# Moving the sums of the expert rows into the stage that follows, tile groups at a time

## Chip, core and metric

One core of one Trainium2 chip runs the whole program. The metric is the device time in microseconds (us), median of 3 runs.

## What is computed

The program runs six blocks over x, 2048 rows of 256 float32 numbers: an expert block, causal attention, an expert block, a LoRA block, latent attention (MLA), a LoRA block. Cut to what matters here:

```python
x = x + 0.5 * moe(layernorm(x))        # 16 experts, the best 2 per row
x = x + attention(layernorm(x))        # 16 heads, masked scores are 0, not left out
x = x + 0.5 * moe(layernorm(x))
x = x + 0.5 * lora(layernorm(x))       # base product + 8 gated adapters of rank 16
x = x + mla(layernorm(x))
x = x + 0.5 * lora(layernorm(x))

def moe(x):
    top_vals, top_ids = top_k(x @ router_w, 2)
    combine = scatter(softmax(top_vals), top_ids)
    return sum(combine[:, e:e+1] * (silu(x @ W1[e]) @ W2[e]) for e in range(16))
```

## The kernel before

x stays in SBUF as 16 tiles of 128 rows (`g.X[:, t, :]`). Each block is a stage with its own instruction block; at its end all engines meet at a barrier, and SP then gives every new semaphore a credit (L117) for which the first instructions of a stage wait. Every engine runs its list in the written order.

**Expert stage** (`moe_stage`, L176). Rows are normalized, routed and scattered by POOL's indirect DMAs (L531) into slots sorted by expert; 48 slot tiles go through W1, SiLU and W2; ACT stores each result tile to `slots_out` in DRAM (L435). When all are stored, POOL gathers two rows per row of x (L540 and L541, two indirect DMAs per tile, 32 in all). For every two tiles DVE adds both, times their gates, to X (L397, L401) and takes the statistics (`bn_stats`, L406), in `Fori` loops with register-indexed operands. From tile 8 on, POOL waits before a gather until DVE has added the tile that holds the buffer.

**Attention stage** (`attention_stage`, L545). A prologue aggregates statistics of all 16 tiles (L129), takes square root (ACT, L135) and reciprocal (DVE, L140), then normalizes the 8 tiles of the first sequence one by one (L146, two buffers); PE transposes (L759), ACT copies (L943), and after each four tiles PE projects queries and keys (L784). ACT keeps their high part (L957), DVE makes the low part (L1059), SP places both in 12 DMAs (L669) in QT and KT, once POOL has filled these with constants (L678, L679). PE makes the values (L765), POOL sums them over later tiles (L690), PE turns these into rows (`later_values`, L773, L776), and then come the rough scores (L799) that DVE reduces to maxima (L1069, L1071), and the first true scores (L820). After that a loop of 8 groups of 24 slots runs, with the second sequence's rows as filler.

**LoRA stage** (`lora_stage`, L1152). All 16 tiles are normalized, transposed (L1232), copied and multiplied with adapter and router weights (L1224); DVE routes eight tiles (`routed(0)`, L1349 to L1372) and the other eight (`routed(1)`). Between, PE does base products (L1242) and the products that fold the MLA weights (L1256, L1264), whose copies precede `exps(1)` in ACT's list. SP loads this stage's and the MLA weights at its start (L1183 to L1193).

## Time and profile before

| | us |
|---|---|
| median of 3 runs | 2453.71 (2453.22 to 2461.1) |
| the profiled execution, its own time | 2456.94 |
| its span, first to last instruction | 2455.0 |
| from the first gather to the attention stage's first instruction | 311.20 to 372.20 |
| from there to the first rough score | 372.20 to 416.72 |
| from the first rough score to the first true score | 416.72 to 440.70 |
| from the second gather phase's start to the LoRA stage's first instruction | 1117.16 to 1175.57 |
| from there to the first update of X by the LoRA stage | 1175.57 to 1216.75 |

PE is busy for 82% of the span, DVE for 53%. Times below count from the span's first instruction.

### The profile page before, as it was taken

The page shows a single profiled execution, that of the slowest core. Times are in us where ns is not written, and L with a number is a line of the kernel's source. Part 1 is how long each engine was busy: PE and PEld are TensorE (multiplying, and loading weights), DVE is VectorE, ACT ScalarE, POOL GpSimd, SP SyncE. Part 2 cuts the span into 40 slices and gives each one's busy share as a digit, 9 for nine tenths or more (in the row PEclk, how much of TensorE's full clock was granted, in tenths as well). Part 3 has the DMA queues.
Part 4 walks back from the last instruction along what each step waited for, and adds up shares of the span by engine and source line. Part 5 has one row for each costly group of instructions (what it writes and reads, how often), then busy time and mean ns, then how long its engine had stood idle before and what let it go on. Part 6 is the DMA issues. An engine that isn't in the chain of part 4 may idle for free. (4 is left out here: it accounts for less than half of the span.)

```text
span 2455.0 us, 31084 instructions
## 1 busy us (share of the span) xinstructions
PE 2009.6 (82%) x8676; PEld 1240.3 (51%) x8677; DVE 1291.3 (53%) x2882; ACT 779.4 (32%) x1288; POOL 811.1 (33%) x624
## 2 busy tenths in 40 slices
PE   4499906888988739991568999999978999999986
PEld 4366604455544526660454555555536555555455
DVE  4222232677777432222655666666655666666525
ACT  1122203455545312220322333333421333333312
POOL 2200051122112320005202555555521555555631
PEclk9999956899999769995767999999989999999998
DMA  7311122132221541112213222222031222222101
GB/s 312 132 60 60 60 73 43 26 48 31 27 33 20 225 169 60 62 60 79 94 45 80 52 52 52 52 51 51 10 77 24 52 52 52 51 51 51 28 1 46
DMA packets 85575, 159.78 MB, mean 65 GB/s; under 512 B 14880, under 2 KB 49264, under 8 KB 83184
## 3 DMA queue, kind: packets, MB, share of 16 engines
q1 hardware_dynamic: 63216, 127.25, 19.9%
q0 software_dynamic: 6144, 16.79, 2.1%
q10 hardware_dynamic: 16128, 14.69, 1.7%
q8 instruction: 42, 0.69, 0.1%
q14 instruction: 45, 0.37, 0.1%
HBM read 69.34 MB, written 27.39 MB: 39 GB/s over the span
## 5 line engine op out<-in xcount | busy, mean ns | idle before, releaser
L1589 POOL TENSOR_TENSOR mla_PS<-mla_PS,mla_PT 128x1024 f32<-128x1024 f32 x192 | 458.3, 2387 | 237.5 <-ACT mla_PT L1865 235.0
L1997 DVE TENSOR_REDUCE mla_MXP<-PS 128x1 f32<-128x512 f32 x512 | 342.5, 688 | 228.7 <-PE PS L1668 223.8
L1865 ACT ACTIVATE mla_PT<-PS 128x1024 f32<-128x1024 f32 x256 | 262.6, 1026 | 391.2 <-PE PS L1687 390.8
L1696 PE MATMUL PS<-mla_PT,mla_CN 128*64 128x512 f32 x1024 | 276.6, 619 | 0.2
L1668 PE MATMUL PS<-mla_KH,mla_QH 113*128 113x512 f32 x512 | 212.6, 453 | 33.0 <-DVE mla_MXP L1997 17.9
L387 DVE COPY moe_HT<-PS 128x512 f32<-128x512 f32 x96 | 66.4, 692 | 320.5 <-PE PS L512 314.4
L1687 PE MATMUL PS<-mla_QH,mla_KH 113*128 113x512 f32 x512 | 212.6, 415 | 0.3 <-ACT mla_QH L1852 0.3
L1687 PE MATMUL PS<-mla_QL,mla_KH 113*128 113x512 f32 x512 | 203.8, 398 | 0.0
L1687 PE MATMUL PS<-mla_QH,mla_KL 113*128 113x512 f32 x512 | 202.6, 396 | 0.0
L1668 PEld LDWEIGHTS PS<-mla_KH,mla_QH 113*128 113x128 f32 x512 | 90.3, 192 | 197.5 <-DVE mla_MXP L1997 132.7
L540 POOL DMA_INDIRECT XN<-slots_out,moe_PO x32 | 31.7, 990 | 469.2 <-DMA slots_out<-moe_YS 459.8
L980 ACT ACTIVATE att_PT<-PS 128x1024 f32<-128x1024 f32 (+1 forms) x192 | 152.2, 812 | 106.7 <-PE PS L820 105.2
L506 PE MATMUL PS<-W,moe_ST 128*128 x384 | 178.1, 608 | 2.7 <-DVE moe_ST L382 2.7
L520 PE MATMUL PS<-moe_W,moe_HT 128*128 x768 | 173.7, 379 | 0.0
L1589 POOL TENSOR_TENSOR mla_PS<-mla_PT 128x1024 f32<-128x1024 f32 x32 | 76.3, 2385 | 271.2 <-ACT mla_PT L1865 271.2
L799 PE MATMUL PS<-att_KT,att_QT 128*128 128x512 f32 (+3 forms) x384 | 145.1, 422 | 21.5 <-DVE att_MX L1071 10.1
L1069 DVE CUSTOM_DVE_ANT_0 PS<-PS,att_SEEN 128x128 f32<-128x128 f32 (+3 forms) x256 | 122.7, 508 | 63.1 <-PE PS L799 61.1
L520 PEld LDWEIGHTS PS<-moe_W,moe_HT 128*128 128x128 f32 x768 | 142.2, 190 | 17.3
L2009 DVE RECIPROCAL PS<-PS 128x128 f32<-128x128 f32 x128 | 108.8, 918 | 69.6 <-PE PS L1703 69.6
L1687 PEld LDWEIGHTS PS<-mla_QH,mla_KH 113*128 113x128 f32 x512 | 97.3, 190 | 76.3 <-issue 30.7
L699 POOL TENSOR_SCALAR_AFFINE_SELECT att_PT<-att_PT 128x256 f32<-128x256 f32 x128 | 52.2, 409 | 250.0 <-ACT att_PT L980 249.9
L799 PEld LDWEIGHTS PS<-att_KT,att_QT 128*128 128x128 f32 x384 | 73.7, 207 | 99.8 <-DVE att_MX L1071 38.8
(271 smaller groups left out, 3175.4 us busy)
## 6 DMA issues: line engine op xcount, KB each, us to landing
W<-in_W_dram SPq DMA_DIRECT2D x8, 2048.0 KB
moe_W<-in_W_dram SPq DMA_DIRECT2D x8, 2048.0 KB
moe_XS<-slots_in SPq DMA_DIRECT2D x100, 128.0 KB, 2.0
slots_out<-moe_YS ACTq DMA_DIRECT2D x96, 128.0 KB, 1.7
mla_QH<-mla_SH SPq DMA_DIRECT2D x64, 128.0 KB, 2.4
mla_KH<-mla_SH SPq DMA_DIRECT2D x64, 128.0 KB, 2.4
mla_QL<-mla_SL SPq DMA_DIRECT2D x64, 128.0 KB, 2.4
mla_KL<-mla_SL SPq DMA_DIRECT2D x64, 128.0 KB, 2.4
```

The source lines that it names most:

```text
L506: ins = pe.matmul(bank(2 + u)[:, :], ST[:, u, k, :], g.W1[:, experts[u], k, :], start=(k == 0), stop=(k == KD - 1))
L520: ins = pe.matmul(bank(6 + u)[:, 0:D], HT[:, u, k, :], W2[:, experts[u], k, :], start=(k == 0), stop=(k == KF - 1))
L799: ins = pe.matmul(out[:, m, :], QT[:, H % 2, h, i * P:(i + 1) * P], KT[:, H % 2, h // 2, k0:k0 + w], start=(m == 0), stop=(m == len(hs) - 1))
L980: act.activation(PT[:, kk % 2, 2 * pair:2 * pair + 2, c0:HB], st_banks(s)[:, :, c0:HB], ACT.Exp, scale=SEQ ** -0.5).then_inc(s_p.handle, 1)
L1069: ins = dve.tensor_tensor_reduce(part, part, seen, 1.0, LEAST, ALU.mult, ALU.max, MX[:, q, c, h, t:t + 1])
L1589: pool.tensor_tensor(PS[:, :], PT[:, slot(0), :] if k == 1 else PS[:, :], PT[:, slot(k), :], ALU.add).then_inc(s_ps.handle, 1)
L1668: pe.matmul(bank(piece_bank(n))[:, :], QH[USED, buf, h, tile * P:(tile + 1) * P], KH[USED, buf, h, c * HB:(c + 1) * HB], start=True, stop= ...
L1687: ins = pe.matmul(bank(st_bank(s, h))[:, :], kk[USED, buf, h, ks], qq[USED, buf, h, qs], start=(n == 0), stop=(n == 2))
L1696: ins = pe.matmul(bank(6)[h * DKVL:(h + 1) * DKVL, :], CN[:, b, k, 0:DKVL], PT[:, slot(k), h * HB:(h + 1) * HB], start=(k == 0), stop=(k = ...
L1865: act.activation(PT[:, slot(k), :], banks(st_bank(s, 0), 2)[:, :], ACT.Exp, scale=MLA_SCALE).then_inc(s_p.handle, 1)
L1997: dve.tensor_reduce(MXP[:, n // NPC, c, h, t:t + 1], bank(piece_bank(n))[:, :], AX_X, ALU.max).then_inc(s_mx.handle, 1)
L2009: dve.reciprocal(bank(A)[:, cols], bank(A)[:, cols]).then_inc(s_rc.handle, 1)
```

## The change

The gathers, the two adds and the statistics leave the expert stage. A class `ExpertSums` holds them; its buffers are allocated in the stage that follows, and that stage calls its `gather` in POOL's list and its `add` in DVE's. The positions PO and gates GH become buffers of the whole program. The adds are written out, without loops and registers. Square root and reciprocal of the statistics are taken for four tiles at a time. In the attention stage ACT, no longer POOL, fills QT and KT with constants, and the first `later_values` stand behind the rough scores. In the LoRA stage the last four tiles are summed after `routed(0)`. The third and the other normalizations use the old helpers. Line numbers in rows of the changed program are its own.

```diff
+def part_sd_act(act, g, s_mv, s_sd, n):
+    tiles = slice(n * NT // NB4, (n + 1) * NT // NB4)
+    act.wait_ge(s_mv.handle, s_mv.at((n + 1) * NT // NB4))
+    act.activation(g.SD[:, tiles], g.MV[:, tiles, 1], ACT.Sqrt, bias=g.C[:, C_EPS:C_EPS + 1]).then_inc(s_sd.handle, 1)
+class ExpertSums:
+    def gather(self, pool, tiles):
+        pool.wait_ge(self.s_po.handle, self.s_po.at(1))
+        pool.wait_ge(self.s_yd.handle, self.s_yd.at(16 * NTILE))
+        for t in tiles:
+            if t >= NT // 2:
+                pool.wait_ge(s_second.handle, s_second.at(t - NT // 2 + 1))
+            s_ga = self.s_ga[t // self.PER]
+            pool.indirect_dma_start(self.Y1[:, t, :], None, g.YG, bass.IndirectOffsetOnAxis(g.PO[:, 0, t:t + 1], 0)).then_inc(s_ga.handle, 16)
+            pool.indirect_dma_start(self.Y2[:, t % (NT // 2), :], None, g.YG, bass.IndirectOffsetOnAxis(g.PO[:, 1, t:t + 1], 0)).then_inc(s_ga.handle, 16)
+    def add(self, dve, q, s_mv):
+        dve.wait_ge(self.s_ga[q].handle, self.s_ga[q].at(32 * self.PER))
+        for t in tiles:
+            dve.scalar_tensor_tensor(g.X[:, t, :], self.Y1[:, t, :], g.GH[:, 0, t:t + 1], g.X[:, t, :], ALU.mult, ALU.add).then_inc(self.s_first.handle, 1)
...
@@ attention_stage, gpsimd
-                pool.memset(f32(QT[:, 0, :, :]), 0.0).then_inc(s_fill.handle, 1)
-                pool.memset(f32(KT[:, 0, :, :]), -1.0).then_inc(s_fill.handle, 1)
+                expert.gather(pool, range(NT))
@@ attention_stage, tensor
+                rough_scores(0, range(NPC0))
+                max_rows(0, 0)
+                rough_scores(0, range(NPC0, begin[0]))
                 for t in range(TB):
...
                     later_values(t, bank(6 + t % 2))
                 free[0] = (s_lc, TB)
-                rough_scores(0, range(NPC0))
-                max_rows(0, 0)
-                rough_scores(0, range(NPC0, begin[0]))
@@ attention_stage, vector
-                norm_stats_dve(dve, g, s_mv)
-                norm_rs_dve(dve, g, s_sd, s_rs)
...
+                for half in range(2):
+                    summed(half)
+                    part_rs_dve(dve, g, s_sd, s_rs, half)
+                    for t in range(4 * half, 4 * half + 4):
...
+                summed(2)
                 low(0, 0, bank(4))
                 low(0, 1, bank(5))
+                summed(3)
+                for n in range(2, NB4):
+                    part_rs_dve(dve, g, s_sd, s_rs, n)
...
@@ lora_stage, vector
+                def rows(m):
+                    if sums:
+                        for q in range(2 * m, 2 * m + 2):
+                            sums.add(dve, q, s_mv)
+                        part_rs_dve(dve, g, s_sd, s_rs, m)
...
+                for m in range(1, 3 if sums else 4):
+                    rows(m)
...
                 routed(0)
+                if sums:
+                    rows(3)
```

DVE at the start of the attention stage, before: statistics of all tiles, then the first sequence's eight tiles.

```order
L129 BN_AGGR MV<-ST 128x2 [waits att_x_updated]
L129 BN_AGGR MV<-ST 128x2 x15
L140 RECIPROCAL RS<-SD 128x16 [waits norm_deviations]
L146 TENSOR_SCALAR att_XNS<-X,MV,RS 128x256 [waits norm_reciprocals]
L146 TENSOR_SCALAR att_XNS<-X,MV,RS 128x256
```

The same place in the changed program, from the second pair of tiles (q = 1) to the first row of the third; `moe_rows_gathered1` is the semaphore of that pair's gathers.

```order
L227 SCALAR_TENSOR_TENSOR X<-sums_Y,GH,X 128x256 [waits moe_rows_gathered1]
L227 SCALAR_TENSOR_TENSOR X<-sums_Y,GH,X 128x256
L230 SCALAR_TENSOR_TENSOR X<-sums_Y,GH,X 128x256 [waits moe_first_added] x2
L233 BN_STATS ST<-X 128x6 [waits moe_second_added] x2
L236 BN_AGGR MV<-ST 128x2 [waits moe_row_stats] x2
L154 RECIPROCAL RS<-SD 128x4 [waits norm_deviations]
L160 TENSOR_SCALAR att_XNS<-X,MV,RS 128x256 [waits norm_reciprocals]
L160 TENSOR_SCALAR att_XNS<-X,MV,RS 128x256
L160 TENSOR_SCALAR att_XNS<-X,MV,RS 128x256 [waits att_xnT_in_psum] x2
L227 SCALAR_TENSOR_TENSOR X<-sums_Y,GH,X 128x256 [waits moe_rows_gathered2]
```

Eight instructions per pair now stand in front of what the stage did first, and four tiles are normalized before the third pair.

DVE further on in the changed attention stage: the low parts (L1100) stand between the sixth and the seventh pair, and all of the eighth pair and two reciprocals stand ahead of the first maximum (L1110).

```order
L236 BN_AGGR MV<-ST 128x2 [waits moe_row_stats] x2
L1100 TENSOR_TENSOR att_SL<-PS,att_SH 128x512 [waits att_high_parts] x2
L227 SCALAR_TENSOR_TENSOR X<-sums_Y,GH,X 128x256 [waits moe_rows_gathered6]
...
L154 RECIPROCAL RS<-SD 128x4 [waits norm_deviations]
L154 RECIPROCAL RS<-SD 128x4 [waits norm_deviations,norm_reciprocals]
L1110 ISA PS,att_MX<-PS,att_SEEN 128x128 [waits att_filled_by_act,att_filled,att_rough_scores,att_masks,norm_reciprocals]
```

So the first maximum, which before waited for rough scores alone, now also stands behind the last gather.

DVE in the LoRA stage, before: all tiles, then `routed(0)`, whose first row is L1349.

```order
L140 RECIPROCAL RS<-SD 128x16 [waits norm_deviations]
L146 TENSOR_SCALAR lora_XN<-X,MV,RS 128x256 [waits norm_reciprocals]
L1337 TENSOR_SCALAR lora_HB<-lora_biases 128x256 [waits lora_weights]
L146 TENSOR_SCALAR lora_XN<-X,MV,RS 128x256 x3
L146 TENSOR_SCALAR lora_XN<-X,MV,RS 128x256 [waits lora_xnT_in_psum] x12
L1349 TENSOR_TENSOR lora_LG<-lora_ML,lora_biases 128x64 [waits lora_mids_copied]
```

In the changed program, the end of `routed(0)` and what follows it.

```order
L1435 TENSOR_TENSOR lora_GT<-lora_SH,lora_TS 128x64 [waits lora_routing_step]
L227 SCALAR_TENSOR_TENSOR X<-sums_Y,GH,X 128x256 [waits moe_rows_gathered6,lora_routing_step]
...
L227 SCALAR_TENSOR_TENSOR X<-sums_Y,GH,X 128x256 [waits moe_rows_gathered7]
...
L154 RECIPROCAL RS<-SD 128x4 [waits norm_deviations]
L160 TENSOR_SCALAR lora_XN<-X,MV,RS 128x256 [waits lora_xnT_in_psum,norm_reciprocals]
L160 TENSOR_SCALAR lora_XN<-X,MV,RS 128x256 [waits lora_xnT_in_psum] x3
```

The last four tiles moved from ahead of `routed(0)` to behind it.

## Rows read from the trace of the kernel before

**Rows 1.** Busy us (and instructions) of PE, PEld, DVE, ACT, POOL; PE's clock, DMA share, GB/s.
```profile
311.20:372.20 61.00, 0.00 (x0) 0.00 (x0) 22.37 (x48) 0.00 (x0) 30.96 (x32) 0.50 0.24 69
372.20:416.70 44.50, 28.15 (x86) 19.96 (x87) 6.63 (x30) 17.09 (x30) 9.80 (x9) 0.73 0.34 59
```

**Rows 2.** Timeline of the first gather phase: start, duration, instruction, idle time before it.
```profile
311.20 0.98 POOL L540 DMA_INDIRECT XN<-slots_out,moe_PO  x1 [230.56 <-DMA slots_out<-moe_YS]
...
317.98 0.98 DVE L397 SCALAR_TENSOR_TENSOR X<-XN,moe_GH,X  x2 [12.37 <-DMA moe_Y<-slots_out,moe_PO]
...
323.19 0.99 DVE L397 SCALAR_TENSOR_TENSOR X<-XN,moe_GH,X  x2 [1.69 <-DMA moe_Y<-slots_out,moe_PO]
...
348.84 0.48 DVE L401 SCALAR_TENSOR_TENSOR X<-moe_Y,moe_GH,X  x1 [5.04 <-issue]
...
350.85 0.94 POOL L541 DMA_INDIRECT moe_Y<-slots_out,moe_PO  x1 [0.30 <-issue]
...
368.86 0.95 DVE L406 BATCH_NORM_STATS2 ST<-X  x2
```

**Rows 3.** DVE's sequencer and engine at the second add, both gather phases: ns min/median/max.
```profile
L401 DVEq FUSED_REGOPS  x48: 2/93/711, 319.2 to 1173.7; - x48
```

**Rows 4.** Timeline of the second expert stage's scatters.
```profile
849.74 1.46 DVE L146 TENSOR_SCALAR XN<-X,MV,RS 128x256 f32<-128x256 f32 x4
850.15 0.96 POOL L531 DMA_INDIRECT slots_in<-XN,moe_PI  x1 [0.31 <-DVE XN L146]
...
862.34 0.37 ACT L415 COPY moe_XT<-PS 128x256 f32<-128x256 f32 x1 [8.05 <-remote]
...
864.08 1.28 ACT L420 ACT_TABLE_LOAD   x1
```

**Rows 5.** Timeline of the attention stage's prologue.
```profile
372.20 1.17 DVE L129 BATCH_NORM_AGGREGATE MV<-ST 128x2 f32<-128x6 f32 x16 [2.40 <-SPq L117]
...
375.37 0.73 DVE L146 TENSOR_SCALAR att_XNS<-X,MV,RS 128x256 f32<-128x256 f32 x2
...
379.78 3.38 PE L784 MATMUL PS<-att_XT,att_Wqk 128*128 128x512 f32 x4 [0.46 <-ACT att_XT L943]
...
389.56 1.29 DVE L1059 TENSOR_TENSOR att_SL<-PS,att_SH 128x512 fp32r<-128x512 f32 x2 [5.41 <-POOL att_KT L679]
...
396.62 0.59 SPq L669 DMA_DIRECT2D att_QT<-att_SL  x1
397.34 0.37 ACT L947 COPY att_VV<-PS 128x256 f32<-128x256 f32 x1 [1.33 <-PE PS L765]
...
407.44 1.19 PE L773 MATMUL PS<-att_VV,att_SLOW 128*128 128x256 f32 x2 [5.44 <-POOL att_VS L690]
...
416.72 0.74 PE L799 MATMUL PS<-att_KT,att_QT 128*128 128x128 f32 x4
...
440.70 1.05 PE L820 MATMUL PS<-att_QT,att_KT 128*128 128x512 f32 x2
```

**Rows 6.** DMA issues from 388 to 400 us: KB each, us from issue to landing.
```profile
q1 hardware_dynamic: 457, 1.28, 80.5%
att_QT<-att_SL SPq DMA_DIRECT2D x2, 128.0 KB, 7.2
```

**Rows 7.** Timeline of the LoRA stage.
```profile
1183.56 4.81 DVE L146 TENSOR_SCALAR lora_XN<-X,MV,RS 128x256 f32<-128x256 f32 x7
...
1194.18 0.74 DVE L1349 TENSOR_TENSOR lora_LG<-lora_ML,lora_biases 128x64 f32<-128x64 f32 x1
...
1199.59 3.62 PE L1242 MATMUL PS<-lora_Wbase,lora_XT 128*128 128x256 f32 x16
...
1200.95 0.90 DVE L1378 TENSOR_TENSOR lora_GM<-lora_ML,lora_GT 128x128 f32<-128x128 f32 x4
...
1211.53 0.22 DVE L1353 TENSOR_REDUCE lora_SM<-lora_EX 128x8 f32<-128x64 f32 x1 [9.03 <-ACT lora_EX L1290]
```

**Rows 8.** DMA queues from 1175 to 1215 us.
```profile
q1 hardware_dynamic: 1728, 5.69, 39.9%
```

More of the change, by code:

```diff
@@ L121, in norm_sems @@
 def norm_sems(g, turn):
-    return (g.sem("norm_" + n, each, turn) for n, each in (("stats", NT), ("deviations", 1), ("reciprocals", 1)))
+    return (g.sem("norm_" + n, each, turn) for n, each in (("stats", NT), ("deviations", NB4), ("reciprocals", NB4)))
 def norm_stats_dve(dve, g, s_mv):
@@ L201, in moe_stage @@
     s_yd = S("expert_out_stored", 16 * NTILE)
-    NQ = 8
-    s_ga = [S(f"rows_gathered{q}", 32 * NT // NQ, pool_dma=True) for q in range(NQ)]
-    s_add = S("first_added", NT)
+    g.sums = ExpertSums(g, rep)
     BT = NT // NB4
@@ L224, in moe_stage @@
         PF = sb("PF", [P, 2, NT])
-        PI, PO = sb("PI", [P, 2, NT], I32), sb("PO", [P, 2, NT], I32)
+        PI, PO, GH = sb("PI", [P, 2, NT], I32), g.PO, g.GH
         NI = sb("NI", [P, NE], I32)
@@ L630, in attention_stage @@
         SEEN = sb("SEEN", [P, HB])
+        expert = g.sums.buffers(ctx)
         SLOW = sb("SLOW", [P, P])
@@ L937, in _ @@
                 act.wait_ge(s_x.handle, s_x.at(0))
-                norm_sd_act(act, g, s_mv, s_sd)
-                nc.scalar.preload_act_table(ACT.Exp)
                 def xt_copy(t, src):
@@ L1005, in _ @@
                 ones = lambda n: bcast(one, 1, n)
+                for u in range(2):
+                    act.activation(QT[:, u, :, :].rearrange("p h (n c) -> p (h n) c", c=P), ones(HG * TB), ACT.Copy, scale=0.0).then_inc(s_afill.handle, 1)
+                    act.activation(KT[:, u, :, :].rearrange("p h (n c) -> p (h n) c", c=P), ones(2 * TB), ACT.Copy, scale=-1.0).then_inc(s_afill.handle, 1)
                 for half in range(2):
+                    part_sd_act(act, g, s_mv, s_sd, half)
                     for t in range(4 * half, 4 * half + 4):
@@ L1020, in _ @@
                 later_weight(0, 0)
+                for t in range(TB):
+                    later_copy(t, bank(6 + t % 2))
                 for G in range(NG):
@@ L1176, in lora_stage @@
         GM, MT = sb("GM", [P, NR, LE * LR]), sb("MT", [P, NR, P])
+        sums = g.sums.buffers(ctx) if ahead else None
         bank = g.bank
@@ L1203, in _ @@
                     pool.memset(ahead.GK[:, :], 0.0).then_inc(ahead.s_gk.handle, 1)
+                    sums.gather(pool, range(NT))
                 pool.wait_ge(s_hb.handle, s_hb.at(1))
@@ L1284, in _ @@
             def _(act):
-                norm_sd_act(act, g, s_mv, s_sd)
-                nc.scalar.preload_act_table(ACT.Exp)
+                if not sums:
+                    norm_sd_act(act, g, s_mv, s_sd)
+                    nc.scalar.preload_act_table(ACT.Exp)
                 def exps(h):
@@ L1296, in _ @@
                 for t in range(NT):
+                    if sums and t % NR == 0:
+                        part_sd_act(act, g, s_mv, s_sd, t // NR)
                     act.wait_ge(s_xtp.handle, s_xtp.at(t + 1))
@@ L1390, in _ @@
                 routed(0)
+                if sums:
+                    rows(3)
                 for t in range(NR):
@@ L2141, in macaron_program @@
         g.banks = lambda n, m: PS[:, n:n + m, :].rearrange("p b c -> p (b c)")
-        g.s_second = [g.sem(f"second_added{r}") for r in range(2)]
+        g.PO, g.GH = g.sb(ctx, "PO", [P, 2, NT], I32), g.sb(ctx, "GH", [P, 2, NT])
         def experts(rep):
```

123 lines of the change are left out of this document (64 added, 59 removed).

## Prediction

> **What bounds the kernel now.** The busy times by stretch come first [rows 1]. From 311.20 to 372.20 us PE and ACT do nothing at all, DVE is busy for 22.4 us and POOL for 31, and the DMA engines are a quarter busy. The second phase, from 1117.16 to 1175.57, is its twin. So in 119 us of the span only the gathers and the sums run. Behind each phase stands a prologue in which PE, ACT, DVE and SP hand single tiles to each other, and which needs only a few of the 16 tiles to start. The rows to look for in the timeline are those that pace a phase. POOL issues a gather every 1.25 us (0.95 us and 0.30 idle), 32 of them from 311.20 to 351.79 [rows 2]. The first pair of tiles is being added 2.0 us after its fourth gather was issued (317.98 against 311.20 + 3 x 1.25 + 0.95 = 315.9), the second pair 5.2 us later. The eighth pair's rows are therefore there at about 353.8, but DVE ends its sums only at 369.8: it fell back, with up to 5.04 us of "issue" before a single add [rows 2]. The sequencer's rows tell why: a register operation, which takes 93 ns in the median, takes up to 711 ns [rows 3], while the add itself stays at 0.48 us [rows 2]. Behind the last gather the delays end. So the phase is bound by POOL's issue for 42.6 us and then by 16 us of DVE's backlog.
>
> In the prologue of the attention stage the things to see are four tiles in 4.4 us (375.37 to 379.78), the projection of 3.4 us, twelve placements by SP, the last of them issued at 396.62, values on PE at 1.7 us a tile (ACT's copy of 0.37 and 1.33 idle before it), the wait of PE for POOL's sums until 407.44, and the rough scores from 416.72 [rows 5].
>
> **The attention stage, step by step.** I count from the first gather, G. The gather at 311.20 waits for the landing of the last store [rows 2]; the barrier and SP's credit cost 2.4 us at the present start of the stage [rows 5] and would run beside that landing. I take G 0.5 us later than before, 311.7.
>
> A pair costs DVE two first adds, two second adds and two statistics, 0.48, 0.48 and 0.48 us each [rows 2], and two aggregations of 0.07 (1.17/16) [rows 5]: 3.1 us with the gaps. Its rows come at G+6.8, 12.0, 17.1, 22.3, 27.4, 32.6, 37.7 and 42.6 [rows 2].
> - Tiles 0 to 3: second pair added 15.1, root and reciprocal 0.7, four tiles 4.4, projection 3.4: 23.6. DVE is free at 19.8.
> - Tiles 4 to 7: third pair 22.9, fourth 26.0, 0.7, four tiles 31.1, projection 34.5, ACT's high part 35.1.
> - Fifth pair 34.1, sixth 37.2, the two low parts (1.29 us [rows 5]) 38.5.
> - Placements: 0.6 us an issue [rows 5], eight from 35.1, the four of the low parts until 42.7, since SP's issues leave short gaps. Before, the last landed 7.2 us after its issue, with these DMAs at 80.5% of the 16 engines [rows 6]; so they are bound by the DMA engines, not by SP. Beside them the gathers take 0.24 of the engines' time in [rows 1]; over 8 us that adds 2 us. Landed: 42.1 (start of the last issue) + 7.2 + 2 = 51.3, taken as 52.
> - PE's values: 34.5 + 8 x 1.7 = 48.1. ACT's last copy and two roots 1.0, DVE's reciprocals 0.5: 49.7. Eighth pair, if its gather lands 3 us late behind the placements: 45.6 + 3.1 = 48.7. Both lie ahead of 52.
>
> The rough scores thus start at 311.7 + 52 = 363.7 instead of 416.72: 53.0 us earlier. Of this, the sums on POOL are hidden, since they run behind the gathers and beside the rough scores. `later_values` are not: from 407.44 to 416.72 they took 9.3 us of PE, and now these stand between the rough scores and the first true score, which waits for them. From the first rough to the first true score were 24.0 us (416.72 to 440.70), paced by DVE's maxima; PE's 9.3 us come on top. That leaves 43.7. The constants, two fills more on ACT, cost nothing: ACT has nothing else before G+15, while POOL's fills stood before the low parts (DVE waited 5.41 us for them [rows 5]); without that cover they would cost ACT about those 5.4 us. Delays like those of [rows 3] touch the path where a chain is not paced by the data; 1.5 to 2 us for them. **Attention: 42 us saved**.
>
> **The LoRA stage.** Its gathers start at 1117.16 before, 1117.7 now. Sixth pair landed 32.6, added 35.7, root and reciprocal 36.4, four tiles normalized (four buffers, so without the round trip, 0.4 us each) 38.0. `routed(0)` from 1194.18 to 1200.95 took 6.8 us [rows 7]: 44.8. Seventh and eighth pair, both there by then, 6.2: 51.0; 0.7; four tiles 1.6; transpose, copy and product of the last 1.3: PE begins the base products at 54.6, that is 1172.3, instead of 1199.59 [rows 7]: 27.3 us earlier. Everything from there to the updates is PE and ACT in the order of before: DVE already waited 9.03 us there for ACT's exponentials [rows 7]. To be taken off:
> - ACT's table changes once more: the roots of the last four tiles stand between the two calls of the exponential, and the second load stands right before it in the chain. 1.3 us, the 1.28 of such a load [rows 4].
> - PE comes to the base products out of waiting, at half clock. In the gather phase its granted clock is 0.50 [rows 1]; 16 products took 3.62 us at full clock, so up to 3.6 more. I take 3.3.
> - POOL's 16 bias sums start when the gathers end and run beside DVE's last adds. Before, beside the same sums, seven normalizations took 4.81 us, 0.69 each [rows 7], against 0.37 (0.73 for two) [rows 5]. Eight adds 0.35 longer: 3 us. The bounds are 0 and 5.
>
> **LoRA: 27.3 - 1.3 - 3.3 - 3.0 = 19.7, with 0.2 for delays 19.5 us saved**. The weights, 5.69 MB over the SP queue [rows 8], move from behind the gathers to beside them. They took 39.9% of all engines over 40 us [rows 8], so 16 us of them whole, and slow the first three pairs; the path hangs on the last two, and the stage no longer waits for weights. I take nothing; rival 4 prices the other case.
>
> **Sum.** 42 + 19.5 = 61.5 us. The profiled execution took 2456.94 us (span 2455.0), which lies 3.2 above the median of the runs, 2453.71. Against the median: 2392.2, so **2392 us**.
>
> **Rivals.**
> 1. *The other engines stand still while POOL gathers.* For: the 0.7 us of [rows 3], and the scatters of the second expert stage, where a copy of ACT came 8.05 us after it could, when the scatters had ended [rows 4]. Against: DVE's straight-line normalizations beside the same scatters kept to 1.46 us for four [rows 4]. If tiles 4 to 7 get through only at G+46.4, the projection ends at 49.8, the last placement is issued at 58.0 and lands at 65.2: 377.2 instead of 363.7. In the LoRA stage `routed(0)` begins at 44.2 and the base products at 60.8, leaving 13.5. In all 30.2 + 13.5 = 43.7 us saved: 2410.
> 2. *Cleaner than I think.* The delays came from the loops' register operations and are gone, POOL's sums disturb nothing and PE's clock rises in time: 43.7 + 26 = 69.7 saved: 2384.
> 3. *The normalizations hold up the gathers.* Eight and twelve tiles are now normalized while POOL gathers. If each kept POOL waiting for its whole length, 0.37 us, the gathers would end 3.0 and 4.4 us late; attention has about 3 us of room before 52, LoRA none behind 44.8 but 2.2: some 3 us, 2395. Against it: a scatter beside a normalization took its usual 0.96 us [rows 4]. The Trainium skill (SBUF — State Buffer, Who interferes with whom) states this lock for DVE's two-port modes against POOL's making of descriptors; by that rule the time is the one of this rival, and the row of the scatter does not agree with it.
> 4. *The weights starve the LoRA stage's gathers.* If these run at half pace for 20 us and POOL cannot catch up, the eighth pair is 10 us late: 2402.
> 5. *Slower.* ACT's copies of transposed tiles are on the chain of both stages and of the length of one buffer. If each of the 8 and 16 copies paid a delay of the kind in [rows 4], the saving would be gone at 61.5/24 = 2.6 us a copy; at 8.05 us the kernel would be some 130 us slower. What speaks against it is that no copy of the present prologue, without gathers beside it, pays it: four tiles take 4.4 us [rows 5], and that the delays end with the gathers, after 41 us.
> 6. *Nothing changes*, because the gathers end no earlier and the prologue is bound by its tail. The prologue takes 44.5 us of which about 12 depend on the last tiles; I see no room for it, 1 in 100.
>
> **How the numbers follow.** Chances: forecast 0.50, rival 1 0.24, rival 2 0.12, rival 3 0.05, rival 4 0.05, rival 5 0.03, rival 6 0.01. The forecast's own bounds are 2382 to 2402 (POOL's sums 0 to 5, clock 0 to 3.6, the placements' landing 3 either way, delays 0 to 6). For 8 in 10 I go down past rival 2, to 2376, and up past rival 1, to 2414. A measurement of this kernel tells 0.3%, about 7 us, from no change; faster by more 0.96, within 0.01, slower 0.03.
>
> **What would show it.** Right: the attention stage's first instruction near 311 us, the first normalized tile near 327, rough scores near 364, the first true score near 399, the second gathers near 1076 and the base products near 1133. POOL's gathers still every 1.25 us. Rival 1 would show as idle "issue" or "remote" of several us before ACT's copies and the second projection after 355. Wrong would be a wait of POOL between gathers, a DVE that still adds when the gathers are long over, or a loop of groups after the first true score that takes longer than before.

## The result

The changed kernel takes 2420.95 us (median, 2416.72 to 2427.8), the kernel before 2457.58 in the same comparison: ratio 0.9855, 95% interval 0.9839 to 0.9871. It is faster by 36.6 us, 1.5%, where 61.5 us had been predicted; 2420.95 lies outside the range of 2376 to 2414.

The profiled execution has a span of 2420.1 us against 2455.0. How much earlier each mark comes:

| mark | before | after | earlier |
|---|---|---|---|
| first gather | 311.20 | 311.92 | -0.7 |
| first rough score | 416.72 | 371.96 | 44.8 |
| first true score | 440.70 | 403.82 | 36.9 |
| last update of X by attention | 823.42 | 786.73 | 36.7 |
| first expert product, second expert stage | 903.33 | 870.59 | 32.7 |
| first gather of the second phase | 1117.16 | 1084.98 | 32.2 |
| base products | 1199.59 | 1161.53 | 38.1 |
| first update of X by the LoRA stage | 1216.75 | 1180.09 | 36.7 |
| end of the span | 2455.0 | 2420.1 | 34.9 |

("True score" is the first product of exact scores; the rough scores only serve to find maxima.) So almost all of the gain is the attention stage's. The LoRA stage gives 4.5 us from its first gather to its first update.

The busy time by stretch, of the changed kernel: from the first gather to the first rough score, from the first gather to the base products, and 13 us in the middle of the first phase (from:to, length; busy us and instructions of PE, PE's weight loads, DVE, ACT and POOL; granted clock; DMA share; GB/s):

```profile
311.92:371.96 60.04, 19.30 (x57) 11.10 (x57) 25.70 (x79) 24.29 (x30) 35.62 (x38) 0.64 0.49 114
1084.98:1161.53 76.55, 19.98 (x97) 18.67 (x98) 37.71 (x129) 13.68 (x38) 42.71 (x48) 0.58 0.37 130
340.00:353.00 13.00, 3.02 (x5) 1.47 (x6) 5.75 (x16) 1.12 (x3) 9.76 (x10) 0.50 0.35 102
```

Against [rows 1] the work of all engines now lies in one stretch of 60.0 us and not in 105.5. But in the last row ACT does three instructions in 13 us and PE five, with tiles 4 to 7 waiting.

The timeline of that place in the changed kernel (start, length, engine, line, operation, buffers, idle time before it and what ended it; in this and the other timelines rows of other instructions between those shown are left out, also where no dots stand):

```profile
338.29 0.37 ACT L974 COPY att_XT<-PS 128x256 f32<-128x256 f32 x1 [1.51 <-PE PS L790]
340.41 0.37 ACT L974 COPY att_XT<-PS 128x256 f32<-128x256 f32 x1 [1.75 <-issue]
344.63 0.37 ACT L974 COPY att_XT<-PS 128x256 f32<-128x256 f32 x1 [3.84 <-issue]
346.01 0.48 DVE L230 SCALAR_TENSOR_TENSOR X<-sums_Y,GH,X 128x256 f32<-128x256 f32 x1 [0.43 <-DVE X L227]
347.41 0.48 DVE L230 SCALAR_TENSOR_TENSOR X<-sums_Y,GH,X 128x256 f32<-128x256 f32 x1 [0.92 <-remote]
350.22 0.37 ACT L974 COPY att_XT<-PS 128x256 f32<-128x256 f32 x1 [5.22 <-remote]
350.64 3.75 PE L815 MATMUL PS<-att_XT,att_Wqk 128*128 128x512 f32 x4 [9.00 <-issue]
351.61 0.18 DVE L236 BATCH_NORM_AGGREGATE MV<-ST 128x2 f32<-128x6 f32 x1 [1.66 <-remote]
356.54 0.58 ACT L988 CAST att_SH<-PS 128x512 fp32r<-128x512 f32 x1 [5.95 <-remote]
...
371.96 1.09 PE L830 MATMUL PS<-att_KT,att_QT 128*128 128x128 f32 x4 [9.06 <-DMA att_QT<-att_SL]
```

The four copies of tiles 4 to 7 should be done within 4.4 us [rows 5]. The first starts at 338.29 and the last at 350.22, and the three behind the first come after an idle time that no wait for data explains: "issue" and "remote", the profile's words for idle time at whose end it finds no instruction or DMA that had been waited for. The second projection starts 38.7 us behind the first gather (predicted 31.1), the high part at 44.6 (predicted 34.5), the rough scores at 60.0 (predicted 52). It looks like the backlog of [rows 2], now on ACT, with PE behind it, and in code without a loop. POOL itself is hardly held up: its last gather starts 39.8 us behind the first, 39.6 before. One of the two gathers of each tile, both phases together (shortest, median and longest in ns):

```profile
L218 POOL DMA_INDIRECT sums_Y<-slots_out,PO x32: 942/946/1178, 311.9 to 1123.0; - x32
```

The same in the LoRA stage of the changed kernel:

```profile
1112.30 0.48 DVE L230 SCALAR_TENSOR_TENSOR X<-sums_Y,GH,X 128x256 f32<-128x256 f32 x1 [0.93 <-remote]
1117.20 0.18 DVE L236 BATCH_NORM_AGGREGATE MV<-ST 128x2 f32<-128x6 f32 x1 [1.22 <-remote]
1124.89 0.37 ACT L1349 COPY lora_XT<-PS 128x256 f32<-128x256 f32 x1 [5.33 <-remote]
1130.00 0.30 ACT L148 ACTIVATE SD<-MV,C 128x4 f32<-128x4 f32 x1
1130.34 0.18 DVE L154 RECIPROCAL RS<-SD 128x4 f32<-128x4 f32 x1 [12.95 <-ACT SD L148]
1130.55 2.20 DVE L160 TENSOR_SCALAR lora_XN<-X,MV,RS 128x256 f32<-128x256 f32 x4
...
1161.53 3.62 PE L1290 MATMUL PS<-lora_Wbase,lora_XT 128*128 128x256 f32 x16
```

DVE has the statistics of tiles 4 to 7 at 1117.38, but ACT's square root for them stands in ACT's list behind the copies of tiles 0 to 3, and these come late. It runs at 1130.00, after the last gather (1124.26). So twelve of the sixteen tiles go through this stage one group after another behind the gathers, which was to be avoided.

### The profile page after: what moved, and what is told of

It is laid out like the page before. It is cut to its first block and busy times, and to the rows that moved or that the text cites. A ratio compares the mean times of both kernels' runs of the same rounds, so it can differ in the third digit from the quotient of the medians.

```text
span 2420.1 us, 30646 instructions
## 1 busy us (share of the span) xinstructions
PE 2014.6 (83%) x8676; PEld 1244.9 (51%) x8677; DVE 1284.5 (53%) x2888; ACT 789.3 (33%) x1298; POOL 804.7 (33%) x622
## 3 DMA queue, kind: packets, MB, share of 16 engines
q1 hardware_dynamic: 63216, 127.25, 20.2%
## 5 line engine op out<-in xcount | busy, mean ns | idle before, releaser
L1733 PE MATMUL PS<-mla_KH,mla_QH 113*128 113x512 f32 x512 | 212.6, 453 | 34.5 <-DVE mla_MXP L2062 17.9
L1733 PEld LDWEIGHTS PS<-mla_KH,mla_QH 113*128 113x128 f32 x512 | 90.3, 192 | 198.9 <-DVE mla_MXP L2062 132.7
L1110 DVE CUSTOM_DVE_ANT_0 PS<-PS,att_SEEN 128x128 f32<-128x128 f32 (+3 forms) x256 | 122.8, 508 | 54.1 <-PE PS L830 51.7
L730 POOL TENSOR_SCALAR_AFFINE_SELECT att_PT<-att_PT 128x256 f32<-128x256 f32 x128 | 51.9, 407 | 251.7 <-ACT att_PT L1011 251.7
L851 PE MATMUL PS<-att_QT,att_KT 128*128 128x512 f32 (+3 forms) x384 | 121.5, 402 | 0.0
```

The lines of the kernel that those rows point to most:

```text
L851: ins = pe.matmul(st_banks(s)[:, hh, c0:HB], KT[:, G % 2, pair, j * P:(j + 1) * P], QT[:, G % 2, 2 * pair + hh, q * HB + c0:(q + 1) * HB], ...
L1110: ins = dve.tensor_tensor_reduce(part, part, seen, 1.0, LEAST, ALU.mult, ALU.max, MX[:, q, c, h, t:t + 1])
L1733: pe.matmul(bank(piece_bank(n))[:, :], QH[USED, buf, h, tile * P:(tile + 1) * P], KH[USED, buf, h, c * HB:(c + 1) * HB], start=True, stop= ...
```

## Experiments

Theory A: while POOL issues indirect DMAs back to back, the instructions of the other engines are issued late, straight-line code as well as loops; this was rival 1 of the prediction. Against it stand the prediction's likeliest case (only the loops' register operations suffer), the weights' traffic, and the two stages disturbing each other. Times "behind the first gather" come from the profiled execution, one of each kernel; those of the base products are taken at their first weight load, 0.1 us ahead of the product in the table. Ratios come from timed runs and are to the kernel before.

**Each part alone.** `att_only` keeps gathers and sums of the second expert stage as before; `lora_only` does so for the first and leaves the attention stage as before.

```diff
 # att_only
-        sums = g.sums.buffers(ctx) if ahead else None
+        sums = None
-                    sums.gather(pool, range(NT))
+ # in moe_stage, rep 1: the gathers and the Fori sums of before
```

> The attention part of the change alone; the second expert stage keeps gathers and sums as before. Theory A (the other engines' instructions come late while POOL issues gathers back to back, and each stage lost its own part to that): the attention part is worth what the trace of the change shows up to the first true score, 37 us, less the 4 us lost in the second routing if that loss is an effect of the change and not a scatter of the stage: 33 to 37 us faster than before. Theory B (the two parts disturb each other, for instance by what the first leaves behind in the order or the buffers): clearly less than 33 or more than 40. The prediction's own term was 42.

> The LoRA part of the change alone; the first expert stage keeps its gathers and sums, the attention stage is as before. Theory A: the LoRA part is worth what the trace of the change shows from the second gather phase to the base products, some 6 us, and 2.5 at the end of the span, so 2 to 7 us faster than before. Theory B: if the stage itself gains the 19.5 us of the prediction and the loss is only an effect of the other part, 15 to 20 us faster.

`att_only`: 2421.25 us, ratio 0.9864 (0.9839 to 0.9889), 33 us. `lora_only`: 2455.64 us, ratio 0.9984 (0.9974 to 0.9994), 4 us. The parts add up, so neither spoils the other; the LoRA part is worth a fifth of its 19.5 us also by itself.

**A probe.** In the kernel before, ACT has nothing to do beside the gathers. Small copies there, each a column of 128 numbers, show how instructions are issued.

```diff
+                act.wait_ge(s_yd.handle, s_yd.at(16 * NTILE))
+                for n in range(PROBES[rep]):          # 300, 230
+                    if rep and n:
+                        act.wait_ge(s_pr.handle, s_pr.at(n))
+                    ins = act.copy(PR[:, n:n + 1], g.C[:, n:n + 1])
+                    if rep:
+                        ins.then_inc(s_pr.handle, 1)
```

> The kernel before, with small copies on ACT (one column each, nothing depends on them, their results unused) beside both gather phases, where ACT otherwise does nothing: 300 in a row without waits in the first phase, 230 in the second each of which waits for the one ahead. Theory A (every instruction comes late): the copies keep their length and their spacing, some 0.2 us, in the first 15 us of the gathers, then the spacing grows to about 0.7 us in both phases and falls back when the gathers end. Rival (only waits on semaphores come late): the first phase's copies keep their spacing throughout and only those of the second phase grow. Rival (loops and register operations alone are slowed, as the prediction's likeliest case had it): neither grows.

The probe in the timeline of ACT, first phase (gathers from 311.12):

```profile
311.89 6.60 ACT L445 COPY moe_PR<-C 128x1 f32<-128x1 f32 x69
318.83 0.19 ACT L445 COPY moe_PR<-C 128x1 f32<-128x1 f32 x1 [0.34 <-issue]
...
329.48 0.19 ACT L445 COPY moe_PR<-C 128x1 f32<-128x1 f32 x1 [0.51 <-issue]
330.17 0.19 ACT L445 COPY moe_PR<-C 128x1 f32<-128x1 f32 x1 [0.50 <-issue]
330.88 0.19 ACT L445 COPY moe_PR<-C 128x1 f32<-128x1 f32 x1 [0.51 <-issue]
332.28 0.28 ACT L445 COPY moe_PR<-C 128x1 f32<-128x1 f32 x2 [1.21 <-issue]
334.37 0.19 ACT L445 COPY moe_PR<-C 128x1 f32<-128x1 f32 x1 [1.81 <-issue]
```

Each copy keeps its 0.19 us throughout. What grows is the distance from one start to the next: 0.093 us at first, then 0.70, 1.40, 2.09, steps of 0.70. Copies without a wait are late too, so it is not the semaphores. Nor is it the loading of ACT's code: from 323 to 343 us, where the copies come this late, the queue for instructions moved a single packet. That a port to memory holds them up is not excluded by a run; the unchanged 0.19 us speaks against it. In the second phase, with copies 0.223 us apart, distances over 0.6 us begin 12.7 us behind the first gather; with copies 0.093 apart they begin after 8.4, sooner than the 15 us expected. That loops alone suffer is refuted, and so is "only waits". From 341.20 to 347.65 us POOL itself stood still, waiting for DVE, and the copies were soon back at 0.09 us.

**Breaks.** `probe_pause` is the probe with POOL stopping ahead of tiles 4, 8 and 12, in the second phase 2 us longer each time, by six small fills; `pause` does this in the changed kernel, `before_pause` in the kernel before; `held` only delays the MLA weights; `pause_held` is both.

```diff
 # pause (in gather), and the same two lines in before_pause
+            if t in (4, 8, 12):
+                q = t // self.PER - 1
+                pool.wait_ge(self.s_ga[q].handle, self.s_ga[q].at(32 * self.PER))
 # held (SP's list of the LoRA stage)
+                    sp.wait_ge(sums.s_ga[7].handle, sums.s_ga[7].at(32 * sums.PER))
                     for dst, name in ((ahead.WKT, "WkT"), ...
```

> The same probe, but POOL stops ahead of gathers 9, 17 and 25: in the first phase until the gathers issued so far have landed (some 2.5 us), in the second also for six small fills (some 2 us more). Theory A in the form that the delays need 15 us of gathers without a break: no stretch is longer than 10 us now, so the copies keep their spacing throughout. In the form that every gather beyond the twelfth or so delays, break or not: the spacing grows as in the probe without pauses.

> The changed kernel, but POOL stops ahead of the gathers of tiles 4, 8 and 12, in both stages, until the gathers issued so far have landed: three breaks of some 2.5 us a phase, so gathers that end 7.5 us later. Theory A (a stretch of gathers without a break is what delays the other engines): the second projection comes at about 34 us behind the first gather, not 38.7, the rough scores at 54 to 56, not 60.0; in the LoRA stage the base products come some 66 us behind the first gather, not 76.6. Together 10 to 16 us faster than the changed kernel: 2405 to 2411. Rival (the delays come from the sum of the work or from the number of gathers): the breaks are paid in full, 10 to 15 us slower than the changed kernel.

> The changed kernel, but SP loads the MLA weights (5.3 MB) only when the LoRA stage's gathers have landed. Rival 4 of the prediction (the weights starve the gathers): the LoRA stage's gathers land in their usual 2 us, the first pairs are added 4 to 6 us earlier, and the base products come 5 or more us earlier. Theory A (the stage is lost to the delays from 15 us after the first gather on, which the weights don't cause): the first pairs come 4 to 6 us earlier, but the stretch behind them stands still as before, and the base products keep to 76 us behind the first gather or gain 1 to 3 us; total within 4 us of the changed kernel.

> Both of the above at once. Theory A: the breaks in the LoRA stage work better without the weights beside the gathers, since each break lasts only until a landing that comes 2 us after the issue; 2 to 5 us faster than with the breaks alone. If the products that use the weights (after the base products) then wait for them, this gain is lost again; I expect them to be there, 24 us of transfer against some 17 us from the last gather to the first product that needs them, so a wait of up to 7 us is possible.

> The kernel before, with the same three breaks in each gather phase and nothing else changed. Theory A: DVE no longer falls back behind the gathers; it ends some 5 us behind the last gather and not 16, while the gathers end 7.5 us later: 3 to 4 us less per phase, so 5 to 8 us faster than before. Rival (the loops' register operations themselves are slow beside gathers): DVE still falls back and the breaks are paid, 10 us or more slower.

In `probe_pause` the distance stays at 0.223 us for all of the second phase. In the first it grows at the end of each stretch and a break ends that at once (mean over stretches of 4 us, counted from the first gather, at most 0.26 us, in the probe up to 1.63):

```profile
323.35 0.28 ACT L449 COPY moe_PR<-C 128x1 f32<-128x1 f32 x2 [1.05 <-issue]
324.07 0.19 ACT L449 COPY moe_PR<-C 128x1 f32<-128x1 f32 x1 [0.44 <-issue]
324.77 8.16 ACT L449 COPY moe_PR<-C 128x1 f32<-128x1 f32 x87 [0.51 <-issue]
```

| kernel | median us | ratio to before (95%) |
|---|---|---|
| `before_pause` | 2450.55 | 0.9963 (0.9946 to 0.9979) |
| `held` | 2418.88 | 0.9834 (0.9818 to 0.9851) |
| `pause` | 2411.16 | 0.9799 (0.9783 to 0.9816) |
| `pause_held` | 2405.69 | 0.9782 (0.9766 to 0.9799) |

A kernel whose gathers end 5 us later is faster, before and after the change. In `pause` the base products come after 72.2 us, not the 66 expected: its breaks last until landings that the weights make late, and its second gather phase is 11.9 us longer. In `pause_held` the prologue of the attention stage keeps to the schedule of the prediction:

```profile
341.43 0.80 ACT L980 COPY att_XT<-PS 128x256 f32<-128x256 f32 x2 [0.46 <-issue]
342.28 3.78 PE L821 MATMUL PS<-att_XT,att_Wqk 128*128 128x512 f32 x4 [0.46 <-ACT att_XT L980]
346.10 0.59 ACT L994 CAST att_SH<-PS 128x512 fp32r<-128x512 f32 x1 [3.87 <-PE PS L821]
...
363.86 1.09 PE L836 MATMUL PS<-att_KT,att_QT 128*128 128x128 f32 x4 [10.11 <-DMA att_QT<-att_SL]
```

With its first gather at 311.94 this is a high part after 34.2 us and rough scores after 51.9; predicted were 34.5 and 52. Of the 8.1 us won here against the changed kernel only 4.1 are left at the first true score (87.8 us behind the first gather, not 91.9): the first maximum, which stands behind the last gather, now starts 4.2 us behind the first rough score and not 0.85, as the breaks make the last gathers late. `held` brings the base products 4.5 us forward (76.4 to 71.9 behind the first gather): rival 4 was real at that size, beside rival 1. Its expectation gave 1 to 3 us, too little. With the breaks as well (`pause_held`) they come after 66.0.

**Where the idle time of POOL lies.** `breaks_6_12` has two breaks a phase (ahead of tiles 6 and 12) with held weights. `probe_fill` and `fills` have no breaks and no waits for landings, but a small memset between gathers.

```diff
+    def fill(self, pool, n):
+        pool.wait_ge(self.s_fill.handle, self.s_fill.at(n))
+        pool.memset(self.PZ[:, :], 0.0).then_inc(self.s_fill.handle, 1)
 ...
+            self.fill(pool, 2 * t)
             pool.indirect_dma_start(self.Y1[:, t, :], ...
+            self.fill(pool, 2 * t + 1)
             pool.indirect_dma_start(self.Y2[:, t % (NT // 2), :], ...
```

> The kernel pause_held with two breaks a phase (ahead of tiles 6 and 12), so stretches of twelve gathers, 15 us, and not of eight. The probes had delays from 8 to 12 us after the first gather on. Theory A: 2.5 us a phase are saved at the breaks, and delays come back at the end of each stretch; if these fall on the chain (the fourth tile's copy, the second projection), they cost what was saved: within 3 us of pause_held. If delays needed 15 us and more, 4 to 5 us faster.

> The probe (300 copies of ACT without waits in the first phase, 230 that wait for each other in the second), and POOL spreads its idle time: one small fill, about half a us, ahead of every second gather in the first phase and ahead of every gather in the second, no wait for a landing. Form 1 of theory A (it is the mean rate of the gathers that counts): 8 us of fills in the first phase take the place of the 7.5 us of breaks, and the delays shrink to what probe_pause showed, a mean spacing under 0.3 us; in the second phase none. Form 2 (POOL must stop until all has landed): the spacing grows to 0.7 us and more in the first phase as in the plain probe, and also in the second, only later.

> The changed kernel with the MLA weights held and the bias sums late, as in late_bias, but without breaks: instead one small fill on POOL ahead of every gather, as in the second phase of probe_fill, which spaced the gathers 1.45 us apart and not 1.25. Form 1 of theory A (the mean rate counts): 32 fills cost 6.4 us a phase, about what three breaks cost, no delays come back: second projection and rough scores as in pause_held within 2 us, total within 3 us of late_bias. Form 2 (POOL must stop until all has landed): the second projection comes 38 us or more behind the first gather again and the total is over 2412.

`breaks_6_12`: 2403.16 us, 0.9768 (0.9751 to 0.9785), 2.5 us below `pause_held`, as expected (within 3). In `probe_fill` POOL's second phase runs so (first two rows), and all of ACT's 69 probe copies in 15 us of it keep their place (third row: count, shortest, median and longest in ns); in the same 15 us of the plain probe there are 19 (fourth row):

```profile
1131.23 0.95 POOL L558 DMA_INDIRECT XN<-slots_out,moe_PO  x1 [0.16 <-issue]
1132.18 0.34 POOL L561 MEMSET moe_PZ<- 128x256 f32 x1
```

```profile
L448 ACT COPY moe_PR<-C x69: 191/191/192, 1129.8 to 1145.0; 128x1 f32<-128x1 f32 x69
```

```profile
L445 ACT COPY moe_PR<-C x19: 191/191/193, 1129.8 to 1143.7; 128x1 f32<-128x1 f32 x19
```

A gather every 1.45 us delays none of these copies; one every 1.25 us does. With a fill ahead of every second gather only (1.35 us apart on average), the mean distance of the first phase's copies still rose to 0.54 us. That a memset between two gathers is enough, at any pace, is thereby unlikely, and three breaks a phase come to the same mean pace (45.0 us for 31 distances, 1.45 each). So it is the mean pace of POOL's indirect DMAs that counts, and they need not have landed; form 2 is refuted. In the real chain `fills` took 2410.62 us, 0.9792 (0.9771 to 0.9812). Its high part came after 35.7 us and its base products after 62.4, as form 1 wants. Its rough scores did not keep to form 1: they came after 55.6 us, 3.7 later than in `pause_held`, where 2 were allowed. The last placement was issued 1.5 us later and took 2.2 us longer to land. Its total is 6.3 us above `late_bias`, not within 3, and 4.0 us of that lie at the start of the kernel: its first expert product came at 102.1 us, that of `late_bias` at 98.1, and of the changed kernel at 97.0, all in the same untouched code.

**POOL's bias sums.** `late_bias` adds these lines to `pause_held`, `late_only` to the changed kernel, `best` to `breaks_6_12`.

```diff
                 pool.wait_ge(s_hb.handle, s_hb.at(1))
+                if sums:
+                    pool.wait_ge(s_xn.handle, s_xn.at(NT))
                 for t in range(NT):
```

> The kernel with breaks and held weights (pause_held), but in the first LoRA stage POOL starts its sixteen bias sums only when the last tile is normalized, so they no longer run beside the routing and the last sums of DVE. In pause_held the first routing's small operations took 0.65 us each behind the start of POOL's sums and 0.2 ahead of it. Theory C (the second part of the shortfall of this stage is POOL beside DVE): the first routing takes 4 to 6 us less, the last normalizations 0.4 us each and not 0.55, and the base products come 5 to 6 us earlier; 12 us of bias sums then lie in DVE's wait for the second exponentials and cost nothing: 5 us faster than pause_held. Rival (the small operations are slow for another reason, or the sums come back on the path ahead of the first update): within 1.5 us of pause_held.

> The changed kernel with nothing but the late bias sums: the term of the prediction that took 3.0 us for POOL beside DVE's last sums, by itself. In the changed kernel the first routing took 8.7 us with 2.63 of them a wait for its exponentials, so 6.1 without, nearly the 6.8 of before; there the bias sums run mostly beside the third and fourth group's sums and normalizations (2.20 us for four against 1.44). Expected by theory C: 1 to 3 us faster than the changed kernel. If the term was right, 3 us.

> Breaks ahead of tiles 6 and 12, held weights and late bias sums together: 2403.2 of the kernel with breaks at 6 and 12, less 1.5 to 5 us of the late sums: 2398 to 2402, faster than both kernels and than the other variants.

DVE in the first routing of `pause_held`, beside POOL's sums, and in `late_bias`, without them:

```profile
1132.24 0.65 DVE L1436 TENSOR_TENSOR lora_G<-lora_OH,lora_M 128x64 f32<-128x64 f32 x1
1133.60 0.65 DVE L1438 TENSOR_TENSOR lora_SH<-lora_G 128x64 f32<-128x64 f32 x1
```

```profile
1129.18 0.23 DVE L1438 TENSOR_TENSOR lora_G<-lora_OH,lora_M 128x64 f32<-128x64 f32 x1
1129.70 0.22 DVE L1440 TENSOR_TENSOR lora_SH<-lora_G 128x64 f32<-128x64 f32 x1
```

The base products come 3.8 us earlier in `late_bias` (62.2 against 66.0) and 3.2 us in `late_only` (73.2 against 76.4), so the prediction's 3.0 us for this were near. The totals, 2404.29 (0.9768, 0.9747 to 0.9789) and 2424.03 (0.9855, 0.9836 to 0.9875), don't show it, nor does `best` (2409.61, 0.9793, 0.9773 to 0.9813). In `late_only` and `best` the untouched first routing took 4 to 5 us more, the first expert product coming at 100.9 and 101.6. In `late_bias` it came at 98.1, 1.1 us later than in `pause_held`; there the profiled execution lost 3.9 us behind the first update by the LoRA stage (1243.4 us to the end, not 1239.5), which no run explains. All three missed what was expected of their totals.

**The routings.** In an untouched part of the changed kernel, ACT's copies of the last tiles stand beside POOL's scatters:

```profile
815.59 0.80 ACT L459 COPY moe_XT<-PS 128x256 f32<-128x256 f32 x2 [4.09 <-issue]
822.10 0.37 ACT L459 COPY moe_XT<-PS 128x256 f32<-128x256 f32 x1 [5.71 <-issue]
828.47 0.37 ACT L459 COPY moe_XT<-PS 128x256 f32<-128x256 f32 x1 [6.00 <-remote]
839.84 21.60 ACTq L311 DMA_DIRECT2D slots_in<-Z  x8
```

The last two of these copies stand behind 11.7 us of idle time; in the kernel before it was 10.2, of which [rows 4] shows 8.05. `scatter` adds breaks in the scatters, `scatter_fills` small fills ahead of each from the third tile on (on top of `best`), `after_sfills` the same fills in the changed kernel and nothing else.

```diff
                     for k in range(2):
+                        if t >= 2:
+                            pool.wait_ge(s_fl.handle, s_fl.at(2 * t - 4 + k))
+                            pool.memset(PZ[:, :], 0.0).then_inc(s_fl.handle, 1)
                         pool.indirect_dma_start(g.XG, ...
```

> The kernel pause_held with breaks in the scatters of both routings as well: POOL stops ahead of the scatters of tiles 2, 6, 10 and 14 until those so far have landed. Theory A (any indirect DMAs without a break delay the others): the copies of ACT that came 5 to 8 us late there come at once; as POOL itself bounds the scatters, of which the last lands later by the length of the breaks, 0 to 8 us, the sum can go either way: each stage between 4 us faster and 4 us slower; the waits of ACT beside the scatters are the sign, not the time.

> The kernel best, and in both routings one small fill on POOL ahead of every scatter from the third tile on, as fills did for the gathers. The routings are code that the change did not touch. In them the trace shows the same delays: ACT's copies of the last tiles 4 to 9 us late beside the scatters, and the eight DMAs that ACT issues behind them in 21 us, with the slots' first load behind these; with long breaks (the run scatter) those copies came at once and the DMAs took 11 us. Theory A with the mean rate: the copies come at once, the eight DMAs take some 12 us, and each routing ends 3 to 7 us earlier, also where it differs by 5 us between kernels with the same code there: 6 to 14 us faster than best. Rival (the routings end with the scatters themselves, which the fills delay): 0 to 8 us slower.

> The changed kernel with the fills in the scatters alone, its gathers untouched. Theory A: the 4 us that the second expert stage lost between the attention stage's last update and its first expert product come back, and as much in the first: 6 to 14 us faster than the changed kernel; the attention and LoRA stages stay as in the changed kernel.

`scatter`: 2413.8 us, 0.9811 (0.9794 to 0.9829), 8.1 us above `pause_held`. The copies came at once, but in the first routing two breaks lasted 8.9 and 9.7 us, while the queue that brings the expert weights kept the DMA engines busy for 89.7% (40 to 58 us); the first expert product came at 105.3 us, 8.3 later. `scatter_fills`: **2381.17 us, ratio 0.9696 (0.9682 to 0.9711)**, and `after_sfills` 2405.27, 0.9796 (0.9779 to 0.9813). The same place in `scatter_fills`:

```profile
803.01 0.80 ACT L467 COPY moe_XT<-PS 128x256 f32<-128x256 f32 x2 [4.20 <-PE PS L510]
805.01 0.37 ACT L467 COPY moe_XT<-PS 128x256 f32<-128x256 f32 x1 [1.20 <-PE PS L510]
806.19 0.37 ACT L467 COPY moe_XT<-PS 128x256 f32<-128x256 f32 x1 [0.80 <-PE PS L510]
817.65 11.84 ACTq L319 DMA_DIRECT2D slots_in<-Z  x8
```

From the last update by attention to the first expert product it now takes 72.7 us (`after_sfills` 72.6), against 83.9 in the changed kernel and 79.9 before. The first expert product of the program comes at 90.2 and 90.3, against 97.0. So the routing that seemed to scatter by 5 us from kernel to kernel had the same cause, and the fills make it both shorter and the same in both. `after_sfills` leaves the gathers as they were, and its base products come 76.4 us behind the first gather, as in the changed kernel; its rough scores come after 57.2, 2.8 us earlier than there, which is not explained. `scatter_fills` was outside its expectation, 28 us faster than `best` by the medians (24 by the ratios, as the kernel before was 4.6 us faster in this comparison too) where 6 to 14 were expected; `after_sfills`, some 15 us faster than the changed kernel, was just outside. Of its 28 us, 11.4 us lie in the first routing (90.2 against 101.6 us) and 12.5 in the second (72.7 against 85.2), more than ACT's copies alone, since the eight DMAs behind them need half the time. It beats both kernels.

## Why the prediction was wrong

The miss is 61.5 - 34.9 = 26.6 us of span: 5.1 in the attention stage, 4.7 between its first true score and the second gather phase, 15.0 in the LoRA stage, 1.8 behind it.

- **The step that failed** is "Delays like those of [rows 3] touch the path where a chain is not paced by the data; 1.5 to 2 us for them", with 0.2 us in the LoRA stage, and the reading behind it that register operations are slow beside gathers. The runs show that all instructions of ACT and DVE can be issued late once POOL has issued indirect DMAs every 1.25 us for some 8 to 13 us. Rival 1, at 0.24, had the mechanism, not the sizes: it priced attention at 30.2 us saved and LoRA at 13.5. Measured are 36.9 and 4.5.
- **Evidence weighed wrongly.** Four normalizations of DVE that kept to 1.46 us beside scatters [rows 4] were taken as proof that straight-line code is safe. They stood 8.6 us behind the first scatter (849.74 against 841.11), where the delays only begin. The copy of ACT that came 8.05 us late stood in the same group of rows and was given to rivals 1 and 5.
- **Attention.** The first projection starts 18.2 us behind the first gather (worked out: 20.2), the second at 38.7, not 31.1. Rough scores 44.8 us earlier, not 53.0. Without delays (`pause_held`) 51.9 against 52 predicted, so landing times, placements and issue were right there. `later_values` and its surroundings cost 7.9 us (31.9 from rough to true score against 24.0), predicted 9.3; in `pause_held` it is 11.9, with the later first maximum in it. Without the delays the first true score comes 4.1 us earlier (`pause_held`), nearly the 5.1 that attention missed.
- **The fills on ACT** cost nothing, as said: they end before the first square root.
- **LoRA.** Base products after 76.4 us, predicted 54.6. Taken apart by runs: 4.5 us are the weights' traffic, predicted as nothing (rival 4: first add 10.9 us behind the first gather, not 6.8); 5.9 more come back with breaks although these end the gathers 5.7 us later, so some 11.6 us are delays, an estimate that takes the later end as paid in full; 3.8 are the bias sums, predicted 3.0. That leaves 62.2 less some 5.6 for the breaks, 56.6 against 54.6, and the remaining 2.0 are as much as the clock can have cost (below).
- **The clock** did cost something, but one step earlier than predicted, and less. In the changed kernel PE waited for 12.2 us until 1156.36 and began the last four tiles at half clock: the granted clock was 0.50 until 1159.8, then 1.00. At half clock PE started a tile every 1.33 to 1.39 us; before the change, at full clock, every 0.68 to 0.73. Three such steps make up to 2 us (an estimate from these rows), where 3.3 had been taken off for the base products themselves; these ran at full clock and took 3.62 us, as before. **The table load** cost 1.4 us (from base products to first update 17.16 before, 18.56 after), predicted 1.3.
- **Rival 3** did not happen: with twelve tiles normalized beside them, POOL's gathers kept to 946 ns in the median and 1200 at most, and the last one starts 39.8 and 39.3 us behind the first, 39.6 and 39.6 before. The Trainium skill (SBUF — State Buffer, Who interferes with whom) has DVE's two-port forms lock out POOL's making of descriptors. The trace shows no such lock for these normalizations; whether they ran in a two-port form no run shows.
- The other way round, beside POOL's sums DVE's operations with two inputs in SBUF took 0.65 us and not 0.23. The Trainium skill says so of exactly these (the same page and section): the second input comes through the read port shared with POOL. The trace agrees.
- **The second routing** lost 4 us that no step spoke of (83.9 us from the last update by attention to the first expert product, 79.9 before). It was not counted because its code is untouched.

## What to carry over

Look at the pace at which POOL issues indirect DMAs before putting other engines' work beside them. Here one every 1.25 us held up ACT and DVE after about 10 us; one every 1.45 us held up no copy of the probe, a short break every 8 to 12 of them left little, and 28 fills of 0.33 us in each routing were worth some 15 us in the changed kernel by themselves. When one kind of instruction looks slow beside some traffic, ask of the trace which engines had anything to issue there at all; a row that kept its pace is only evidence if it stood as late in the traffic as the work that is to be moved. And where two kernels differ by 5 us in code that both share, look there: in this case it was the same wait, at another length.

## What the runs showed of the hardware

- The delays come in steps of 0.70 us, on ACT as on DVE (its adds start 1.40 us apart at 346.01 and 347.41), and slow the issue of DMAs too (eight by ACT in 21.6 us, not 11.8), while the instructions themselves keep their length (0.19 us for a probe copy at a distance of 0.093 or of 2.09 us).
- They build up: in the probe the first come 8.4 us after the first gather when ACT issues a copy every 0.093 us, 12.7 us after when it issues one every 0.223 us. They are gone with the first break (in `probe_pause` 87 copies without a gap from 324.77 us on).
- The Trainium skill (SBUF — State Buffer, Who interferes with whom) has it, in its rules on ports, that "PE and ACT never wait on anyone". The probe's copies agree in their lengths, 0.19 us at either distance. The time is lost ahead of the recorded instruction.
- What lies between POOL's indirect DMAs and the issue of the other engines is not settled. Waiting for data, semaphores, landed DMAs, loops and the loading of code are excluded by the runs above, a memory port only as far as the unchanged lengths tell; no run tells apart what is left. Whether PE's own issue suffers isn't shown either: it waited for ACT and DVE.
